# A 64-group attention with output weights fetched per row, third and second buffers, and a group's values and denominators weighed in one run

### What is the reference?

```python
def _L0_attn_a_ref(x, wq_w, wq_b, wk_w, wk_b, wv_w, wv_b, wo_w, wo_b):
    ...
    H = 32
    HKV = 1
    HD = D // H
    b, t, d = x.shape
    q = (x @ wq_w.T + wq_b).reshape(b, t, H, HD)
    k = (x @ wk_w.T + wk_b).reshape(b, t, HKV, HD)
    v = (x @ wv_w.T + wv_b).reshape(b, t, HKV, HD)
    ...
    scores = jnp.einsum('bqhd,bkd->bhqk', q, k1) / jnp.sqrt(jnp.float32(HD))
    causal = jnp.tril(jnp.ones((t, t), dtype=bool))
    scores = jnp.where(causal, scores, -jnp.inf)
    weights = jax.nn.softmax(scores, axis=-1)
    attn = jnp.einsum('bhqk,bkd->bqhd', weights, v1)
    attn = attn.reshape(b, t, H * HD)
    return attn @ wo_w.T + wo_b
```

### What does the change do?

The query weights, the attention result and the normalised input get more buffers, and `q_stack` a third. Keys and values of a row get a tile of their own. The output weights are no longer resident: they are split during steps 0 and 1, stored to DRAM, and each half is fetched before it is used, once a row (the halves need 4 MB each with both parts). The first row of the input is loaded and normalised among the staging of the query weights. The projection and transposition of the next row are spread over two steps, the output tiles over two steps of four tiles each, and the values and denominators of a group are weighed in one run at the beginning of the next step, where one quarter of the blocks was weighed in the middle of the group's own step before. The same number of attention and projection matmuls is issued.

```diff
+        wo_split = nc.dram_tensor("wo_split", (2, 2, P, CH, HALF), F32).ap()
+        wo_hi, wo_lo = sb("wo_hi", [P, CH, HALF], F32R), sb("wo_lo", [P, CH, HALF], F32R)
...
-        wq_hi, wq_lo = sb("wq_hi", [P, CH, P], F32R), sb("wq_lo", [P, CH, P], F32R)
-        xr = sb("xr", [P, 2, D])
+        wq_hi, wq_lo = sb("wq_hi", [P, 2, CH, P], F32R), sb("wq_lo", [P, 2, CH, P], F32R)
+        xr = sb("xr", [P, TILES, D])
...
-        q_stack = sb("q_stack", [KROWS + 1, 2, GH, T], F32R)
+        q_stack = sb("q_stack", [KROWS + 1, 3, GH, T], F32R)
...
-        att = sb("att", [P, T])
-        stats, mean_var = sb("stats", [P, 2, 2, 6]), sb("mean_var", [P, 2, 2])
-        var_eps, inv_std, neg_half = sb("var_eps", [P, 2]), sb("inv_std", [P, 2]), sb("neg_half", [P, 1])
...
-        staged += [(wo_t[c * P:(c + 1) * P, :], wo_hi[:, c, :], wo_lo[:, c, :]) for c in range(CH)]
+        staged += [(wq_t[c * P:(c + 1) * P, :], wq_chunk(at_hi, at_lo, c), wq_chunk(wo_hi, wo_lo, c)) for c in range(CH)]
...
+                    if n % 2 == 0 and n // 2 < TILES:
+                        t = n // 2
+                        sp.dma_start(xr[:, t, :], x[0, t * P:(t + 1) * P, :]).then_inc(xr_in[t], DMA)
...
+                    if n % 2:
+                        moments(dve, 0, n // 2)
+                    elif n:
+                        normalise(dve, 0, n // 2 - 1)
...
+        def coming(M, g):
+            b = M // GROUPS + 1
+            return b if M % GROUPS == g and b < BATCH else None
+
+        def finishes(M):
+            G = M - 1
+            late = lambda g: g % GROUPS == 0 and g > 0
+            return [g for g in ([G - 1] if late(G - 1) else []) + ([] if late(G) else [G]) if inside(g)]
+
+        def output_half(M):
+            return (M // GROUPS - 1, M % GROUPS) if M >= GROUPS and M % GROUPS < 2 else None
...
+                def load_wo_chunk(c):
+                    s = c % TILES
+                    if c < TILES:
+                        sp.wait_ge(xt_ready, 2 * (s + 1))
+                    else:
+                        sp.wait_ge(wolo_done, s + 1)
+                    sp.dma_start(xr[:, s, :], wo_t[c * P:(c + 1) * P, :]).then_inc(xr_in[s], DMA)
+
+                def store_wo_chunk(c):
+                    sp.wait_ge(wolo_done, c + 1)
+                    for part, w in ((0, wo_hi), (1, wo_lo)):
+                        sp.dma_start(wo_split[part, :, :, c, :].rearrange("h p m -> p h m"),
+                                     wo_part(w, c).bitcast(F32)).then_inc(wo_out[c % TILES], DMA)
...
+                def load_wo(b, h):
+                    if b == 0 and h == 0:
+                        for s in range(TILES):
+                            sp.wait_ge(wo_out[s], 4 * DMA)
+                    else:
+                        sp.wait_ge(y_ready, Y_TILES * b + TILES * h)
+                    for part, w in ((0, wo_hi), (1, wo_lo)):
+                        sp.dma_start(w[:, :, :].bitcast(F32), wo_split[part, h]).then_inc(wo_in, DMA)
...
-                    if G >= 2:
-                        sp.wait_ge(st_ready, U * (G - 1))
+                    if G >= 3:
+                        sp.wait_ge(st_ready, U * (G - 2))
...
+                    if M == -1:
+                        for c in range(TILES):
+                            load_wo_chunk(c)
+                    if M == 4:
+                        load_wo(0, 0)
+                    if M > GROUPS and M % GROUPS == 1:
+                        load_wo(M // GROUPS - 1, 1)
+                    if M > GROUPS and M % GROUPS == 2 and inside(M):
+                        load_wo(M // GROUPS, 0)
...
+                    if M == 0:
+                        for c in range(TILES):
+                            store_wo_chunk(c)
+                            load_wo_chunk(c + TILES)
+                    if M == 1:
+                        for c in range(TILES, 2 * TILES):
+                            store_wo_chunk(c)
+                    for g in (1, 2):
+                        if (b := coming(M, g)) is not None:
...
                         if u == 0 and G:
-                            act.wait_ge(a_done, G)
-                        if u == FIRST_B and G:
                             act.wait_ge(b_done, G)
...
+                def wo_high(c):
+                    s = c % TILES
+                    act.wait_ge(xr_in[s], (2 + c // TILES) * DMA)
+                    if c == 0:
+                        act.wait_ge(wq_out, 2 * CH * DMA)
+                    if c >= TILES:
+                        act.wait_ge(wo_out[s], 2 * DMA)
+                    nc.scalar.copy(wo_part(wo_hi, c).rearrange("p a m -> p (a m)"), xr[:, s, :]).then_inc(wohi_done, 1)
...
+                def wo_low(c):
+                    dve.wait_ge(wohi_done, c + 1)
+                    nc.vector.tensor_tensor(wo_part(wo_lo, c).rearrange("p a m -> p (a m)"), xr[:, c % TILES, :],
+                                            wo_part(wo_hi, c).rearrange("p a m -> p (a m)").bitcast(F32),
+                                            ALU.subtract).then_inc(wolo_done, 1)
...
-                def weigh_first(G):
-                    pe.wait_ge(sel_done, TILES * G + 1)
+                def weigh_all(G):
+                    pe.wait_ge(sel_done, TILES * (G + 1))
                     if G:
                         pe.wait_ge(att_done, G)
-                    weigh(G, (0,), a_done)
-
-                def weigh_rest(G):
-                    pe.wait_ge(sel_done, TILES * (G + 1))
-                    weigh(G, (1, 2, 3), b_done)
-
-                def output(b):
+                    weigh(G, range(TILES), b_done)
...
+                def output(b, h):
                     pe.wait_ge(olo_done, GROUPS * (b + 1))
-                    for n in range(Y_TILES):
-                        t, h = divmod(n, 2)
...
+                    first, second = coming(M, 5), coming(M, 6)
+                    project = second is None and inside(M + 2)
+                    if project:
                         q_part(M + 2, (0,))
                     if inside(M):
                         tops_turned(M)
-                    if project and not late:
+                    if project:
                         q_part(M + 2, (1, 2))
-                    if b is not None:
-                        transposes(b, 0)
+                    if second is not None:
+                        transposes(second, 2)
                     if inside(M - 1):
-                        weigh_rest(M - 1)
+                        weigh_all(M - 1)
...
                     if inside(M + 1):
                         scores(M + 1, 0)
                         scores(M + 1, 1)
@@ -647,23 +720,19 @@
                             turned_scores(M, u)
                         if u + 2 < U and inside(M + 1):
                             scores(M + 1, u + 2)
-                        if u == 1 and b is not None:
-                            transposes(b, 1)
-                        if project and not late and u < 5:
+                        if project and u < 5:
                             q_part(M + 2, (u + 3,))
-                        if project and late and 1 <= u <= CH:
-                            q_part(M + 2, (u - 1,))
-                        if u == 5 and inside(M):
-                            weigh_first(M)
-                        if u == 5 and b is not None:
-                            transposes(b, 2)
-                    if b is not None:
-                        transposes(b, 3)
-                        kv(b)
-                        q_part(M + 2, range(CH))
-                        values(b)
-                    if (b := last_row(M)) is not None:
-                        output(b)
+                        if second is not None:
+                            if 1 <= u <= 4:
+                                q_part(M + 2, (2 * u - 2, 2 * u - 1))
+                            elif 6 <= u <= 9:
+                                kv_part(second, (2 * u - 12, 2 * u - 11))
+                        if first is not None and u in (6, 9):
+                            transposes(first, (u - 6) // 3)
+                    if second is not None:
+                        values(second)
+                    if (half := output_half(M)) is not None:
+                        output(*half)
```

More of the change, by code:

```diff
@@ L28, in attention_program @@
                (3, (0, 1, 2, 3))]
-    U, FIRST_B = len(S_UNITS), 4
+    U = len(S_UNITS)
     S0, ST0, PROJ, AV, DEN, MISC = 0, 2, 4, 5, 6, 7
@@ new lines, in r_load, with inv_sqrt, moments @@
+        def r_load(b):
+            return 2 * b + 5 if b + 1 < BATCH else 2 * BATCH + 2
+        def inv_sqrt(pool, b, t):
+            n = TILES * b + t
+            pool.wait_ge(mv_done, n + 1)
+            nc.gpsimd.tensor_scalar(var_eps[:, t:t + 1], mean_var[:, t, 1:2], EPS, None, ALU.add).then_inc(eps_done, 1)
+            pool.wait_ge(eps_done, n + 1)
+            nc.gpsimd.tensor_tensor(inv_std[:, t:t + 1], var_eps[:, t:t + 1], neg_half[:, :], ALU.pow).then_inc(std_done, 1)
```

(243 more changed lines are left out.)

222 lines of the change are left out of this document (101 added, 121 removed).

### What did one profiled run look like?

How to read it: one execution, slowest core, us unless ns; L and a number is a source line. 1 busy time by engine, 2 the same in 40 slices (tenths; PEclk the granted TensorE clock), 3 DMA queues, 4 the chain that set the end, 5 groups by cost and what they waited for, 6 DMA issues and landing times. The chain is left out here.

```text
span 3944.2 us, 42257 instructions
## 1 busy us (share of the span) xinstructions
PE 3167.6 (80%) x16896; PEld 2380.2 (60%) x16896; DVE 1835.1 (47%) x3009; ACT 886.0 (22%) x1620; POOL 816.1 (21%) x1011
## 2 busy tenths in 40 slices
PE   0787978879888798798888778878787878787868
PEld 0565656657566576465665366757575757666656
DVE  4354352443533435435243236555564656564633
ACT  3132221321322213213122013121212122121221
POOL 0011111111111111121112033223232323232311
PEclk9888989979889899897887778988888889898878
DMA  6343233333433334333321400000001010101000
GB/s 214 75 92 72 81 71 90 91 69 81 95 78 79 78 81 97 67 89 78 89 68 44 149 22 22 17 27 11 33 6 38 6 38 6 38 3 41 1 22 22
DMA packets 98086, 234.62 MB, mean 59 GB/s; under 512 B 11962, under 2 KB 31546, under 8 KB 97890
## 3 DMA queue, kind: packets, MB, share of 16 engines
q1 hardware_dynamic: 93376, 228.72, 22.5%
q10 hardware_dynamic: 4514, 3.16, 0.3%
HBM read 139.04 MB, written 41.94 MB: 46 GB/s over the span
## 5 line engine op out<-in xcount | busy, mean ns | idle before, releaser
L414 DVE TENSOR_REDUCE top<-ps_attn 128x1 f32<-128x512 f32 (+3 forms) x704 | 425.4, 624 | 648.6 <-PE ps_attn L568 648.2
L324 ACT ACTIVATE pt<-ps_attn 128x512 f32<-128x512 f32 (+1 forms) x704 | 383.3, 559 | 969.0 <-PE ps_attn L590 967.9
L565 PE MATMUL ps_attn<-k_stack,q_stack 96*128 96x512 f32 (+3 forms) x1024 | 339.4, 389 | 233.1 <-DMA q_stack<-q_lo 173.8
L1250 PE MATMUL ps_mixer<-m_w_hi,m_xt_hi 128*128 128x512 f32 x1024 | 428.2, 418 | 77.3 <-DVE m_xt_lo L1089 77.3
L1251 PE MATMUL ps_mixer<-m_w_hi,m_xt_lo 128*128 128x512 f32 x1024 | 414.9, 405 | 0.0
L1252 PE MATMUL ps_mixer<-m_w_lo,m_xt_hi 128*128 128x512 f32 x1024 | 413.6, 404 | 0.0
L266 POOL TENSOR_SCALAR_AFFINE_SELECT pt<-pt 128x512 f32<-128x512 f32 x256 | 159.7, 634 | 1161.4 <-ACT pt L324 1160.5
L565 PEld LDWEIGHTS ps_attn<-k_stack,q_stack 96*128 96x128 f32 x1024 | 199.2, 215 | 310.3 <-DMA q_stack<-q_lo 185.3
L590 PE MATMUL ps_attn<-q_stack,k_stack 97*128 97x512 f32 (+3 forms) x1024 | 312.4, 368 | 6.1 <-DMA q_stack<-top_rows 5.0
L507 PE MATMUL ps_attn<-xn_hi,wq_hi 128*128 128x512 f32 x512 | 250.2, 489 | 60.3 <-DMA wq_lo<-wq_split 53.2
L1250 PEld LDWEIGHTS ps_mixer<-m_w_hi,m_xt_hi 128*128 128x128 f32 x1024 | 202.6, 198 | 130.4 <-DVE m_xt_lo L1089 87.7
(11 more groups left out here) (193 smaller groups left out, 5269.5 us busy)
## 6 DMA issues: line engine op xcount, KB each, us to landing
xr<-in_a_x SPq DMA_DIRECT2D x64, 512.0 KB, 4.6
wq_hi<-wq_split SPq DMA_DIRECT2D x64, 512.0 KB, 3.6
wq_lo<-wq_split SPq DMA_DIRECT2D x64, 512.0 KB, 4.6
q_stack<-q_hi SPq DMA_DIRECT2D x128, 256.0 KB, 5.6
q_stack<-q_lo SPq DMA_DIRECT2D x64, 256.0 KB, 6.8
x<-xr SPq DMA_DIRECT2D x32, 512.0 KB, 2.6
m_xs<-x SPq DMA_DIRECT2D x32, 512.0 KB
out<-m_xs SPq DMA_DIRECT2D x32, 512.0 KB
```

The lines of the kernel that those rows point to most:

```text
L324: nc.scalar.activation(pt[k][:, heads[0]:heads[0] + len(heads), :].rearrange("p j t -> p (j t)"), ps[:, ST0 + n % 2, 0:width * len(heads)] ...
L414: nc.vector.tensor_reduce(out, ps[:, S0 + n % 2, 0:width * len(heads)].rearrange("p (j k) -> p j k", k=width), AX.X, ALU.max).then_inc(s_u ...
L565: nc.tensor.matmul(bank[:, m * width:(m + 1) * width], q_stack[0:KROWS, G % 2, j, i * P:(i + 1) * P], k_stack[0:KROWS, b % 2, 0:width], st ...
L1250: nc.tensor.matmul(out, a_hi, b_hi, start=first, stop=False)
```

### What were the times without the change?

| quantity | before |
|---|---|
| three timed runs, median | 3949.43 us |
| profiled execution | 3945.88 us |
| its span in the trace | 3944.2 us |
| mean granted TensorE clock | 0.871 |
| PE / DVE / ACT / POOL busy | 80% / 47% / 22% / 21% |
| PE busy from 200 to 400 us | 163.74 us of 200 |
| last residual addition of the attention starts at | 2197.70 us |
| most bytes a second in a fortieth of the span | 214 GB/s (the first one) |

### What happened to the run time?

Change in run time: -4.2%.

The changed kernel took 3780.8 us (median, 3770.95 to 3792.01) against 3945.04 us for the kernel before on the same chip: a ratio of 0.9584, 95% interval 0.9544 to 0.9623, 164 us faster. The profiled execution spans 3772.7 us. The last residual addition of the attention starts at 2030.1 us in place of 2197.7: of the 171.5 us between the two profiled spans, 167.6 us lie in the attention.

A forecast was written before the change was run, and what follows sets the result against it. The prediction took PE in the attention, often waiting for transfers, as nearest its limit: 3949 us less 223 of waits and 70 of clock, plus 60 of losses, gives 3716 us, between 3640 and 3815.

The forecast's parts named there:

- its losses: In the attention: 40 us more waiting of PE for DVE and 20 us for the output weights, 60 us in all.
- the clock: PE in the attention: roughly 50 waits removed, each also costing 1.4 us in slower matmuls, so 70 us won back.
- 223 us of waiting removed: PE's waits in the attention: 145 us for the query operand, 48 for the query weights, about 30 before the first matmul.
- main source: PE's waits for the query operand in the attention: a third buffer lets it be fetched a step earlier, 145 us gained.
- DVE's waits: PE's 57.7 us of waits for DVE in the attention grow by an estimated 40 us.
- the output weights: Attention: their splits in steps 0 and 1 and 4 MB fetches per half cost 20 us in all.
- the waits for the query operand: PE in the attention: the third query buffer takes 145 us of 173.8 us in 43 waits away.
- 48 of the 53.2 us for the query weights: PE's waits in the attention: doubled query weights remove 48 of 53.2 us.
- The forecast of 30 us for the first matmul: Attention's start: first row normalised among the staging and eight fewer chunks ahead of PE take about 30 of 78.8 us.
- DVE's part: Attention: maxima and reciprocals must fit a stretch shorter by the quarter of the weighing that leaves, 40 us more waiting.

### Why the prediction came near in sum and missed in its losses and in the clock

The prediction forecast 3716 us with a range of 3640 to 3815; the kernel took 3780.8. It had 223 us of waiting removed, 70 us won back in the clock and 60 us lost. Direction and main source were right, the losses and the clock were not. The misses, 57 us at DVE's waits, 49 us at the clock and 32 us at the output weights, overlap in part and are together more than the 65 us by which the sum was off. Gains that were priced too low or left out made up the rest: the waits counted on fell by 251.5 instead of 223 us, and another 27.7 us of waits ahead of the transposes of the input went too. So part of the nearness is luck.

**The main cause.** The gain of 164 us is what two causes bring less what a third takes. All of the change except the third operand buffer and the joined weighing gave about 132 us: with two operand buffers and the weighing split in two as before, the kernel took 3818.5 us against 3951.0. No run takes these 132 us apart. The third buffer then gave 172 us (3646.8 us). Joining the weighing at the next step's beginning took 134 us back (3780.8 us). The three make 170 us and not 164, as the kernel before took between 3945.0 and 3951.0 us beside them. Joining the weighing opened a stall of 1.87 us in 62 of the 64 steps, 116.1 us in all: DVE stood at the query's low part, waiting for ScalarE's high part, ahead of the maxima that free PE's next score bank. With two buffers the same stall stands there (116.8 us), but joining the weighing costs only 41 us (3818.5 to 3859.2 us), as PE's waits for the operand's low part fall from 136.8 to 20.3 us beside it. In the kernel before, 2 us of weighing filled that time on PE, and not one wait lay there. Moving the low part behind two maxima on DVE, and nothing else, gave 3640.2 us; doing that and splitting the weighing gave 3658.8 us, no more than either alone.

**The transfers.** The prediction took 145 us of the waits for the query operand away, by the third buffer, and 48 of the 53.2 us for the query weights. That the third buffer ends the waits for the operand was right: 173.8 us before, 2.1 us after. The waits for the row of maxima, which DMA writes into the same operand, were not in the sum; they grew from 5.0 to 19.7 us, and to 48.6 us with the weighing split. That the third buffer is worth the waits that it removes held only where nothing else stood in the step: the third buffer was worth 172 us with the weighing split and 78 us with it joined. A regular step, one without work for the next or the last row, took about 23.3 us before and 22.6 after; the stall took most of the buffer's gain there, for with the low part moved such a step took 19.1 us. The query weights' 53.2 us vanished as forecast.

**The start.** The forecast of 30 us for the first matmul was near: 52.2 in place of 78.8 us, 26.6 us. The first transpose of the maxima even came 53.0 us earlier, but by the fourth group the lead was 27.6 us, as splitting the output weights had entered the first steps, where single waits for the maxima behind such a split lasted 3.24 us. That is 25 us, read from the timeline and from no run without the splits, and fetching the weights once in place of once a row gave 27 us (3753.7 us) with the stall still in the kernel. The prediction had charged 20 us for both together.

**The step that failed: DVE's part.** It was put as "DVE must take maxima and reciprocals in a stretch that is shorter", by a quarter of the weighing, 40 us more waiting. The block that left is one of four, but it has 512 of the 1280 columns that are weighed for a head. Size and mechanism were both off. The waits for the maxima grew by 97.4 us (57.7 to 155.1), and it was the order on DVE: with the same work in it and only the low part moved, they were 71.6 us. A rest is open: 32.1 us then stood ahead of a step's last score unit, by the amount of DVE's work or by the low part's new place. The Trainium skill, in "Perfetto Trace Analysis", section "Tensor Engine Instruction (MATMUL, LD_WEIGHTS)", says that the vector, scalar and GpSimd engines execute strictly first in, first out. The trace agrees: the maxima at 919.68 us stood behind a low part that started at 919.01 us, though the first scores that they read were computed at 916.46 us.

**The clock.** Counting 70 us won back assumed that no new gaps come. PE's busy time in the attention fell by 20.7 us (1762.74 to 1742.04) and its mean granted clock rose from 0.89 to 0.91, since a stall in nearly every step kept sending it down: in one such step it was 1.00 up to the end of the stall of 1.85 us and 0.50 from 1 us behind it, for 4.8 us. With the low part moved, the busy time was 1652.5 us and the clock 0.95. That move took 83.5 us of waits for the maxima and 89.6 us of busy time; as other waits grew, above all those for the row of maxima by 25.7 us, PE's idle time fell by 43.5 us only. So without the stall PE's busy time is 110 us below the kernel before: it was the stall that kept the 70 us away. The Trainium skill, in "TensorE: Matmul & The Clock Gate", section "HAM oscillation — how this bites in real kernels", takes the loss as half of the throttled time. By that rule, 0.91 over 2030.8 us and 0.95 over 1897.7 us are losses of about 183 and 95 us, an estimate; their difference of 88 us agrees with the 89.6 us, within the 20 us or so that the rounding of the two clocks leaves.

### What carries over to other kernels?

Before a block is moved away from its place in an engine's order, look at what runs on the other engines beside it: a block may be the filler of a chain, and the page's totals don't show that, since the wait it covers isn't there yet. Where an operation only feeds a later step, put it behind the ones that free the bank the busiest engine needs next. When several parts are changed at once, run the parts in pairs, as one part's gain can be hidden under a fault that another brought.

### What did the runs show of the hardware that was not expected?

The granted clock fell behind a wait of 1.85 us: matmuls of one shape took 0.39 us before it and 0.63 us 5 us after it. In the kernel with the low part moved, the same place had a wait of 0.33 us, and the clock stayed at 1.00. Over the attention, removing the stall gave PE twice as much in faster matmuls as in idle time (89.6 us beside 43.5 us). Fetching the output weights once a row in place of once moved 310 MB in place of 251 MB over the kernel and cost 27 us only, of which 15.1 us were one wait at the last half.
